# Expert feed-forward of a graph network: weight loads and zeroing during routing, results scattered to node order, merge in linear loads

**Profiler page.** The page is one execution under the profiler, slowest core; times in us unless marked ns, Lnnn a source line. Parts: engine busy times, 40 slices in busy tenths (PEclk is TensorE's granted clock), DMA queues, the critical chain, the costliest instruction groups (busy, mean ns, idle before and its releaser), DMA issues. The chain is left out here.

```text
span 5431.1 us, 86827 instructions
## 1 busy us (share of the span) xinstructions
PE 3664.3 (67%) x14954; PEld 2292.5 (42%) x14955; DVE 3365.2 (62%) x8775; ACT 1713.2 (32%) x5347; POOL 2865.8 (53%) x2394
## 2 busy tenths in 40 slices
PE   0677667677899999550865995666766764049990
PEld 0333322222677777440643563333433434026660
DVE  4555567676999999651445556777777776024443
ACT  1233344343233223110002434555555551001110
POOL 1655488688788888113013326777777731510006
PEclk9888788788999999855558996777677775579995
DMA  8465577677677677705223104444444420431114
GB/s 281 90 109 103 103 120 118 97 117 99 107 107 104 102 102 99 212 30 173 89 86 129 41 18 111 118 120 117 115 115 116 116 61 2 178 134 63 62 57 143
DMA packets 425013, 578.86 MB, mean 107 GB/s; under 512 B 65828, under 2 KB 361083, under 8 KB 422260
## 3 DMA queue, kind: packets, MB, share of 16 engines
q0 software_dynamic: 184000, 280.60, 30.2%
q1 hardware_dynamic: 211176, 245.10, 14.9%
q10 hardware_dynamic: 29664, 51.54, 2.5%
HBM read 321.80 MB, written 256.05 MB: 106 GB/s over the span
## 5 line engine op out<-in xcount | busy, mean ns | idle before, releaser
L355 POOL DMA_INDIRECT agg<-rows,idx x880 | 1524.2, 1732 | 494.9 <-ACT rows L333 266.7
L2625 POOL DMA_INDIRECT ring<-projected,ix x880 | 866.0, 984 | 349.1 <-issue 235.6
L2910 PE MATMUL pa<-weighted,one_hot 128*128 128x264 f32 x1760 | 755.3, 556 | 337.7 <-DVE weighted L2751 326.4
L368 PE MATMUL pr<-XN,mt 128*128 x1760 | 670.1, 470 | 21.2 <-ACT rows L333 0.4
L2910 PEld LDWEIGHTS pa<-weighted,one_hot 128*128 128x128 f32 x1760 | 389.1, 256 | 603.6 <-issue 319.2
L1964 POOL DMA_INDIRECT y_in<-expert_out,expert_row x150 | 143.7, 958 | 857.6 <-PEq L1957 809.1
L339 ACT ACTIVATE mt<-pm 128x128 f32<-128x128 f32 x880 | 242.0, 275 | 754.6 <-PE pm L377 743.3
L2751 DVE TENSOR_TENSOR weighted<-ring,step_weight 128x264 f32<-128x264 f32 x880 | 365.5, 420 | 134.4 <-issue 126.2
L333 ACT ACTIVATE rows<-pr 128x260 f32<-128x260 f32 x880 | 341.0, 387 | 306.4 <-PE pr L368 280.2
L2840 ACT ACTIVATE one_hot<-distance,ones 128x128 f32<-128x128 f32 x880 | 353.4, 402 | 249.2 <-PE pa L2910 228.8
L2760 DVE TENSOR_TENSOR XN<-pa,XN 128x264 f32 x880 | 376.5, 428 | 83.1 <-PE pa L2910 58.0
(11 more groups left out here) (379 smaller groups left out, 6249.2 us busy)
## 6 DMA issues: line engine op xcount, KB each, us to landing
src_rows<-srows SPq DMA_DIRECT2D x110, 512.0 KB
agg<-WS ACTq DMA_DIRECT2D x16, 1625.0 KB, 27.3
agg_in<-agg SPq DMA_DIRECT2D x40, 650.0 KB, 7.1
xi<-expert_in SPq DMA_DIRECT2D x190, 128.0 KB, 2.1
expert_out<-yo ACTq DMA_DIRECT2D x190, 128.0 KB, 1.7
expert_in<-zeros SPq DMA_DIRECT2D x47, 512.0 KB, 5.2
agg<-rows,idx POOLq DMA_INDIRECT x880
ring<-projected,ix POOLq DMA_INDIRECT x880
```

What stands on the lines that cost most here:

```text
L355: pool.indirect_dma_start(out=self.g.agg[a][:, :], out_offset=bass.IndirectOffsetOnAxis(ap=self.IDX[:, h, j:j + 1], axis=0), in_=self.R[:, ...
L368: pe.matmul(self.pr[:, j % 2, 0:GW], self.MT[:, j % 4, :], cut(self.g.XN, at * GW, [1, GW]), start=True, stop=True).then_inc(self.s_r, 1)
L2625: pool.indirect_dma_start(out=RG[:, b, j, :], out_offset=None, in_=flat(g.xp, 0, [XW, NP], [1, XW]), in_offset=bass.IndirectOffsetOnAxis(a ...
L2910: pe.matmul(pa[:, j % 4, 0:AW], OH[:, j % 4, :], PR[:, j % 4, :], start=True, stop=True).then_inc(s_pa, 1)
```

**Starting point.**

| | us |
|---|---|
| median of 3 runs | 5437.14 (5421.52 to 5447.06) |
| the profiled execution's own time | 5432.89 |
| its span in the trace | 5431.1 |
| TensorE busy (granted clock 0.789 in the mean) | 3664.3 |
| VectorE busy | 3365.2 |
| GpSimd busy | 2865.8 |
| scatter to `expert_in`, line 1654, 150 times | 145.4, 969 ns each; 2.4 from issue to landing |
| gather in the merge, line 1964, 150 times | 143.7, 958 ns each; 2.8 from issue to landing |
| first layer: row numbers written / first scatter starts | 2453.76 / 2462.16 |
| first layer: routing, DMA share 0.00 | 2299 to 2432 |
| second layer: routing, DMA share 0.00 | 4525 to 4613 |
| first layer: expert stage, granted clock 0.50 | 2570 to 2822 |

**Task.**

```python
# layer 0: one of 32 experts, hidden size 64
xf = layernorm(x)
idx = argmax(xf @ router_w.T + router_b)
h = relu(xf @ W1[idx] + b1[idx])
x = x + relu(h @ W2[idx] + b2[idx])
# (layer 1's graph and mixing parts stand between)
# layer 1: two of 8 experts, hidden size 512
xf = layernorm(x)
probs = softmax(xf @ gate_w + gate_b)
top2_vals, top2_idx = top_k(probs, 2)
x = x + sum over the two of top2_val * (gelu(xf @ W1[e] + b1[e]) @ W2[e] + b2[e])
```

**Change tried.** Weights: `expert_weights` loads W1 and W2 of the layer (in the first layer b1 and b2 too) while routing runs, into tiles that are held from routing to the experts; the zeroing of `expert_in` is issued behind them in the same block. In the second layer b1 and b2 still load at the start of the expert stage. In the first layer b2 becomes a 65th row of W2, with a row of ones in the transposed hidden tile.

Rows of `expert_in` get a 257th element, the node's row number in `expert_out`, which is now in node order, with 256 spare rows ahead for the padding of steps. In the second layer the numbers are raised by one array's length between the first and the second 50 scatters. Each step of the experts takes the number from its loaded tile on VectorE, and GpSimd stores the step's result by an indirect scatter. The merge loads groups of 5 tiles linearly, two groups in flight, and the output is stored by ScalarE's queue, 5 tiles at a time.

```diff
+XE = D + 1
+TRASH = 2 * P
+def expert_weights(sp, g, w, layer, cfg, fw):
...
+    for c in (0, 1):
+        sp.dma_start(fw.W1[:, :, c, :], w1[:, c * P:(c + 1) * P, :].rearrange("e p h -> p e h")).then_inc(g.s_ffw, 16)
+    if not layer:
+        sp.dma_start(fw.B1[:, :], b1.rearrange("e h -> (e h)").partition_broadcast(P)).then_inc(g.s_ffw, 16)
+    for c in range(HC):
+        sp.dma_start(fw.W2[0:HR, c, :, :], w2[:, c * HR:(c + 1) * HR, :].rearrange("e p d -> p e d")).then_inc(g.s_ffw, 16)
+    if not layer:
+        sp.dma_start(fw.W2[HR:HR + 1, 0, :, :].rearrange("p e d -> p (e d)"),
+                     b2.rearrange("e d -> (e d)").partition_broadcast(1)).then_inc(g.s_ffw, 16)
...
 route_phase, @block.sync
+                expert_weights(sp, g, w, layer, cfg, fw)
+                sp.wait_ge(s_z, 1)
+                for k in range(0, cfg.steps, 4):
+                    m = min(4, cfg.steps - k)
+                    sp.dma_start(flat(g.xe, k * P * XE, [m * XE, P], [1, m * XE]), g.zeros[:, 0:m * XE]).then_inc(g.s_zero, 16)
...
 sort_phase
-                for k in range(0, STEPS_E, 4):
-                    m = min(4, STEPS_E - k)
-                    sp.dma_start(flat(g.xe, k * P * D, [m * D, P], [1, m * D]), g.zeros[:, 0:m * D]).then_inc(s_zero, 16)
...
+                pool.iota(TOKEN[:, :], pattern=[[P, T]], base=TRASH, channel_multiplier=1).then_inc(s_no, 1)
...
                 for j in range(J):
+                    if j % T == 0:
+                        pool.wait_ge(s_id, j // T + 1)
                     pool.indirect_dma_start(
-                        out=flat(g.xe, 0, [D, STEPS_E * P], [1, D]),
+                        out=flat(g.xe, 0, [XE, STEPS_E * P], [1, XE]),
...
+                for k in range(1, TOP):
+                    dve.wait_ge(s_sc, 16 * k * T)
+                    number = cut(XROWS, D, [RW, T])
+                    dve.tensor_scalar(out=number, in0=number, scalar1=float(NP), scalar2=None, op0=ALU.add).then_inc(s_id, 1)
...
 experts_phase, @block.sync
-                for c in (0, 1):
-                    sp.dma_start(cut(g.XN, W1 + c * NE * HID, [HID, NE], [1, HID]),
-                                 w1[:, c * P:(c + 1) * P, :].rearrange("e p h -> p e h")).then_inc(s_w, 16)
...
+                if layer:
+                    sp.dma_start(cut(g.XN, B1, [1, NE * HID]), w.L1_ffn_b1.rearrange("e h -> (e h)").partition_broadcast(P)
                                  ).then_inc(s_w, 16)
+                    sp.dma_start(cut(g.XN, B2, [1, NE * D]), w.L1_ffn_b2.rearrange("e d -> (e d)").partition_broadcast(P)
+                                 ).then_inc(s_w, 16)
...
-                        act.dma_start(flat(g.ye, k * P * D, [D, P], [1, D]), YO[:, u, :]).then_inc(s_o[u], 16)
...
+            @block.gpsimd
+            def _(pool):
+                with pool.Fori(0, TURNS) as i:
+                    for u in (0, 1):
+                        k = i * 2 + u
+                        pool.wait_ge(s_ix, done(k))
+                        pool.wait_ge(s_yo, done(k))
+                        pool.sem_inc(s_gp, 1)
+                        pool.indirect_dma_start(
+                            out=flat(g.ye, 0, [D, ROWS], [1, D]),
+                            out_offset=bass.IndirectOffsetOnAxis(ap=IX[:, u:u + 1], axis=0),
+                            in_=YO[:, u, :], in_offset=None).then_inc(s_o[u], 16)
...
 inputs, outputs on VectorE
+                        dve.tensor_copy(cut(NO, k, [1, 1]), XI[:, u, D:XE]).then_inc(s_no, 1)
...
+                        if again:
+                            dve.wait_ge(s_o[u], 16 * i)
+                        dve.wait_ge(s_no, done(k))
+                        dve.tensor_tensor(out=IX[:, u:u + 1], in0=cut(NO, k, [1, 1]), in1=TR[:, u:u + 1],
+                                          op=ALU.max).then_inc(s_ix, 1)
...
 merge_phase
-                for q in range(J):
-                    if q >= RING:
-                        pool.wait_ge(s_add, q - RING + 1)
-                    j = (q % cfg.top) * T + q // cfg.top
-                    pool.indirect_dma_start(
-                        out=Y[:, q % RING, :], out_offset=None, in_=flat(g.ye, 0, [D, cfg.steps * P], [1, D]),
...
+                for m in range(GROUPS):
+                    if m >= 2:
+                        sp.wait_ge(s_add, (m - 1) * G * TOP)
+                    for k in range(TOP):
+                        sp.dma_start(Y[:, m % 2, k, :, :], flat(g.ye, (TRASH + k * NP + m * G * P) * D, [D, P], [P * D, G], [1, D])
+                                     ).then_inc(s_l[m % 2], 16)
```

More of the change, by code:

```diff
@@ L1448, in _, with route_phase @@
                 dve.wait_ge(s_add, done(T // G - 1))
-def route_phase(nc, g, w, layer, cfg):
+XE = D + 1
+TRASH = 2 * P
+def expert_weights(sp, g, w, layer, cfg, fw):
+    w1, b1, w2, b2 = ((w.L0_ffn_W1, w.L0_ffn_b1, w.L0_ffn_W2, w.L0_ffn_b2) if layer == 0 else
+                      (w.L1_ffn_W1, w.L1_ffn_b1, w.L1_ffn_W2, w.L1_ffn_b2))
+    HR, HC = fw.HR, fw.HC
+    for c in (0, 1):
[7 more added lines that the diff above has]
+                     b2.rearrange("e d -> (e d)").partition_broadcast(1)).then_inc(g.s_ffw, 16)
+def route_phase(nc, g, w, layer, cfg, fw):
     names = ["s_go", "s_xs", "s_keep", "s_xtp", "s_xt", "s_lp", "s_lg", "s_mx", "s_ix", "s_ef", "s_oh", "s_e", "s_sub",
-             "s_ex", "s_sum", "s_ri"]
+             "s_ex", "s_sum", "s_ri", "s_z"]
     with phase(nc, names, ["s_w"]) as (held, sems):
-        (s_go, s_xs, s_keep, s_xtp, s_xt, s_lp, s_lg, s_mx, s_ix, s_ef, s_oh, s_e, s_sub, s_ex, s_sum, s_ri,
+        (s_go, s_xs, s_keep, s_xtp, s_xt, s_lp, s_lg, s_mx, s_ix, s_ef, s_oh, s_e, s_sub, s_ex, s_sum, s_ri, s_z,
          s_w) = sems
@@ L1485, in _ @@
                     dve.sem_inc(s, 2)
+                dve.memset(g.zeros[:, :], 0.0).then_inc(s_z, 1)
                 dve.wait_ge(s_w, 32)
@@ L1605, in sort_phase @@
     names = ["s_up", "s_pw", "s_cn", "s_inc", "s_exc", "s_a", "s_b", "s_pos", "s_row", "s_cmp", "s_le", "s_s",
[L1606 to L1609, removed]
+             "s_tk", "s_ek", "s_er", "s_ei", "s_no", "s_id"]
+    with phase(nc, names) as (held, sems):
+        (s_up, s_pw, s_cn, s_inc, s_exc, s_a, s_b, s_pos, s_row, s_cmp, s_le, s_s, s_tk, s_ek, s_er, s_ei, s_no,
+         s_id) = sems
+        sems.append(g.s_zero)
         s_sc, = pool_sems(nc, ["s_sc"])
@@ L1629, in sort_phase @@
         JN = sb("j_no", [P, J], I32)
+        TOKEN = sb("token_no", [P, T], I32)
         JF = sb("j_f", [P, J])
@@ L1661, in _ @@
             def _(dve):
[L1662 removed]
                 dve.memset(one[:, :], 1.0)
[L1664 removed]
+                dve.memset(A[:, :], 0.0)
                 dve.tensor_scalar(out=up[:, :], in0=g.iota[:, :], scalar1=g.pcol[:, 0:1], scalar2=None,
@@ L1669, in _ @@
                 dve.tensor_copy(JF[:, :], JN[:, :]).then_inc(s_s, 1)
+                dve.wait_ge(s_no, 1)
+                dve.tensor_copy(cut(XROWS, D, [RW, T]), TOKEN[:, :]).then_inc(s_id, 1)
                 dve.wait_ge(s_pw, 2)
@@ L1724, in _, with experts_phase @@
                 pe.matmul(pc[0:1, 0:P], EK[:, :], g.ident[:, :], start=True, stop=True).then_inc(s_er, 1)
[L1727 to L1732, removed]
+def experts_phase(nc, g, w, layer, cfg, fw):
+    names = ["s_go", "s_xp", "s_xt", "s_h", "s_hb", "s_ha", "s_hp", "s_ht", "s_y", "s_yo", "s_no", "s_ix", "s_tr", "s_one", "s_gp"]
+    with phase(nc, names, ["s_w", "s_l0", "s_l1"]) as (held, sems):
+        s_go, s_xp, s_xt, s_h, s_hb, s_ha, s_hp, s_ht, s_y, s_yo, s_no, s_ix, s_tr, s_one, s_gp, s_w, s_l0, s_l1 = sems
+        s_l = (s_l0, s_l1)
+        sems.append(g.s_ffw)
+        s_o = pool_sems(nc, ["s_o0", "s_o1"])
         def sb(name, shape, dt=F32):
@@ L1737, in experts_phase @@
         NE, HID, TURNS = cfg.experts, cfg.hidden, cfg.steps // 2
[L1738 to L1746, removed]
+        HR, HC, HK = fw.HR, fw.HC, fw.HK
+        ROWS = TRASH + cfg.top * NP
+        W1, W2 = fw.W1, fw.W2
+        B1 = 0
+        B2 = NE * HID
+        XI = sb("xi", [P, 2, XE])
         XT = sb("xt", [P, 2, D])
@@ L1749, in experts_phase @@
         HA = sb("ha", [P, 2, HID])
-        HT = sb("ht", [HR, 2, HC * P])
+        HT = sb("ht", [HK, 2, HC * P])
         YO = sb("yo", [P, 2, D])
+        NO = sb("row_no", [P, cfg.steps])
+        IX = sb("row_i", [P, 2], I32)
+        TR = sb("unused_row", [P, 2])
         px = held.enter_context(nc.psum_tensor(own(nc, "px"), [P, 2, 512], F32))
@@ L1755, in experts_phase @@
         py = held.enter_context(nc.psum_tensor(own(nc, "py"), [P, 2, 512], F32))
-        w1, b1, w2, b2 = ((w.L0_ffn_W1, w.L0_ffn_b1, w.L0_ffn_W2, w.L0_ffn_b2) if layer == 0 else
-                          (w.L1_ffn_W1, w.L1_ffn_b1, w.L1_ffn_W2, w.L1_ffn_b2))
-        NWT = 16 * (4 + HC)
+        NWT = 16 * (2 + HC + (0 if layer else 2))
         with nc.Block() as block:
@@ L1786, in _ @@
                 act.sem_inc(s_ha, 2)
-                for s in s_o:
-                    act.sem_inc(s, 16)
```

(164 more changed lines are left out.)

25 lines of the change are left out of this document (7 added, 18 removed).

**Effect.** The kernel now needs 3.1% less time.

The changed kernel takes 5270.82 us (median of 4 runs, 5257.6 to 5279.73) against 5436.03 us (4 runs); the ratio is 0.9693, 95% interval 0.9664 to 0.9721. Forecast were 5278 us, 5245 to 5335. Its profiled execution has a span of 5273.9 us.

A forecast was written before the change was run, and what follows sets the result against it. Transfer waits and GpSimd's gather pace, not arithmetic, were taken to bound the touched stretches. Savings of 8 + 23 + 37 + 25 + 54 + 16 - 4 = 159 us gave 5278 us, 5245 to 5335 with 8 chances in 10.

The forecast's parts named there:

- the three gains that were forecast: Both layers: zeroing out of the sorts (8 + 23 us), weights under routing (37 + 25), faster merges (16 + 54).
- The weights: Start of each expert stage: loads move under routing's idle DMA queues, saving about 37 us (first layer) and 25 (second).
- The zeroing: Before each sort's scatter: GpSimd's wait for zeroing goes, saving about 8 and 26 us, less some 3 in the second layer.
- the raising of the node numbers: Second layer's sort: half of the scatter must land before the numbers are raised, costing some 3 us.
- The merges: Second layer's merge falls from 141 us to 87 at 240 GB/s, 54 less; the first's from 73 to about 57.
- The late end of the scatter: End of each expert stage: GpSimd's result scatter hides, only the last store lands later, costing 2 us a layer.
- The way to slower: Second layer's experts: new stores and VectorE operations open gaps, clock falls to 0.50, some 400 us more; slower had chance 0.03.

**Why the prediction was right.**

The time came out at 5270.8 us where 5278 us was forecast, and the three gains that were forecast are the main causes. That the sum came so close is in part luck. By the traces the merges gave 18 us more than forecast, and the experts gave 12 us that were not forecast at all; against that the late end of the scatters took 14 us more than forecast, and the other terms came out 7 us worse.

**The main cause.** The two feed-forward parts lost 168 us by the traces. The three places that the change aims at gave 181 us: the merges 88.1, the weights 56.5, the earlier start of the scatter into `expert_in` 36.4. The experts gave 12.0 us; the later ends of the expert stages and the longer scatter took 24.8 us back. The merges lost the most: from their first fetch on 22.5 us in the first layer and 65.6 us in the second. With the merge alone put back to one gather of GpSimd per tile and choice, the kernel takes 5351.9 us, 81 us more, although the gathered rows were consecutive; so the linear loads made the gain, and node order was the means to have them. The early weights come next: with them alone put back to the start of the expert stage the kernel takes 5309.2 us, 38 us more, and the gaps there grow by 25.3 and 23.4 us. Last is the early zeroing: with it alone put back into the sort the kernel takes 5303.6 us, 33 us more, and 8.2 and 25.9 us of the two feed-forward parts come back.

**The weights, forecast at 37 + 25 us, measured at 33.2 + 23.3 us.** The forecast let all of the first layer's stall of 42 us go but about 5. The way from the last scatter to the first transpose still holds the scatter's landing, the end of the stage and one load, 12.6 us in all. Nor is the place of the loads all of the 33.2 us: with the weights put back 25.3 us return, and the other 7.9 go with the new form of the loads, b2 as one row among it.

**The zeroing, forecast at 8 us and 26 less 3 us.** The time from routing's last step to the first scatter fell by 9.1 and 27.3 us; the scatter itself became 2.8 and 3.7 us longer. In the second layer 3 us of this had been forecast for the raising of the node numbers, and in the trace the 51st scatter has 2.6 us of idle time ahead of it. In both layers the first scatter takes longer, which was not forecast.

**The merges, forecast at 16 + 54 us: the mis-sized term.** The prediction took the rate of the weight loads, 240 GB/s, for the 19.6 MB of the last merge and came to 87 us. From its first fetch to the end it took 73.1 us, 268 GB/s for the same bytes. In the first layer it took 49.3 us where 57 had been taken, 44 of them for VectorE; VectorE is busy for 39.1 us in the stretch of the changed merge.

**The late end of the scatter, forecast at 2 us a layer, measured at 8.9 and 9.4: the step that failed.** The prediction counted only the later landing of the last store. But a stage that ends on GpSimd's scatter ends late: from the last scatter's end to the next stage's first transfer the changed kernel takes 10.1 us (2778.5 to 2788.6) and 12.6 us (5188.2 to 5200.8), of which 2.4 us is the median landing. With the results stored linearly by ScalarE (as many bytes, but not in node order) the merge's first fetch comes 4.8 and 4.7 us after the last product instead of 14.3 and 16.0, and the kernel takes 5256.9 us. The price stood in the trace of before: its sort ends on the same kind of scatter, at 2525.6 us, and the first weight load was issued at 2533.5. The last scatter of a stage and the first transfer behind it, in the kernel before (sort of the first layer), then in the changed kernel (experts and merge of the first layer, and of the second):

```profile
2524.61 0.97 POOL L1654 DMA_INDIRECT expert_in<-XN,expert_row  x1 [0.30 <-issue]
2533.48 5.27 SPq L1765 DMA_DIRECT2D XN<-in_L_ffn_W_dram  x2
```

```profile
2777.53 0.97 POOL L1832 DMA_INDIRECT expert_out<-yo,row_i  x1 [0.34 <-issue]
2788.64 0.96 SPq L2013 DMA_DIRECT2D y_in<-expert_out  x2
...
5187.20 0.97 POOL L1832 DMA_INDIRECT expert_out<-yo,row_i  x1 [1.37 <-DVE yo L1885]
5200.78 1.53 SPq L2013 DMA_DIRECT2D y_in<-expert_out  x3
```

What the time behind the landing is spent on, the profiles don't show; what it consists of stays open.

**The first layer's experts, forecast unchanged, 11.4 us shorter.** The prediction has no term for this stage; b2 as a 65th row made it shorter. With the product over 64 rows put back alone (and b2 left out) the stage takes 241.9 us instead of 234.4, and TensorE's weight load for it starts 0.33 us late again. The Trainium skill, "TensorEngine Tiling (Array Packing)", section Key Properties, says that a change of the tiling mode drains TensorE; the page lists 64 rows as a mode of its own, and 64 columns too. The gap in this trace, there with 64 rows and gone with 65, agrees for the rows; for the columns the trace shows no such gap, as in the changed kernel the load over 64 columns starts within 0.1 us of the end of the one ahead of it. The other 3.9 us are not settled: with the results stored linearly by ScalarE the stage takes 1.1 us more, so the stores are worth no more than that, and the addition of b2 on VectorE was not tried by itself. The instruction that made it takes 425 ns, and the copy in its place takes 425 ns too.

**The way to slower did not come.** The prediction's was that the new stores open gaps in the second layer's experts and the clock falls. The stage has 453.0 us of TensorE work in 459 us at granted clock 0.99, and took 460.4 us after 461.0.

**What to carry to other kernels.**

Where stages are parted by barriers, look for engines that all stand still behind a transfer at the start of a stage, and for an earlier stage whose DMA share is near zero: here 83 us (48.7 for weights and 34.1 for zeros, by what came back when each was put back) were hidden by issuing the transfers earlier, and routing, under which they run, grew by no more than 0.1 us. If a permutation can be done on the writing side behind long matrix products, the reading side gets linear loads: the scatter of each result was hidden but for its end (the second layer's experts take 460.4 us after 461.0), while the gather of each tile had stood in the open at 1.26 us. Price the end of a stage too: one that ends on a GpSimd scatter gave its successor a start about 10 us later than one that ends on a linear store.

**What the runs showed of the hardware that was not expected.**

- A lone product over 64 rows among products over 128 rows costs TensorE a gap of 0.33 us ahead of its weight loads and one of 0.65 us behind them, at the granted clock of 0.50; with a 65th row neither is over 0.1 us, and 82 steps took 7.5 us less.
- From the end of the last GpSimd scatter to the next stage's first transfer 7.9 to 12.6 us pass in both kernels, for a landing of 2.4 us.
- A gather of 128 rows of 1 KB takes GpSimd 0.95 us and 0.30 us of issue whether the rows are strewn or consecutive.
- The first scatter of each sort is now longer, 3.63 and 2.01 us for about 1.02, when it starts while VectorE compares two operands from SBUF:

```profile
2461.72 3.14 DVE L1716 TENSOR_TENSOR a<-inclusive,last_f 128x1600 f32<-128x1600 f32 x1
2462.08 3.63 POOL L1676 DMA_INDIRECT expert_in<-XN,expert_row  x1 [20.52 <-DVE expert_row L1712]
2464.90 1.82 DVE L1719 TENSOR_REDUCE le<-a 128x50 f32<-128x1600 f32 x1
2466.01 0.99 POOL L1676 DMA_INDIRECT expert_in<-XN,expert_row  x1 [0.30 <-issue]
```

  In this timeline of the changed kernel the scatter ends 0.85 us after that comparison (2464.86 and 2465.71), in the second layer 0.86 us after it (4572.59 and 4573.45), as if its issue had begun only then. The second scatter, beside the reduction that follows, takes 0.99 us as usual. With the zeroing put back into the sort the first scatter comes after the comparison and takes 1.03 and 1.02 us. The Trainium skill, "SBUF — State Buffer", section "SBUF: two separate sides", says that an instruction of VectorE with two operands in SBUF can hold the port pair that it shares with GpSimd for its whole length against work of GpSimd that reads SBUF, and that a DMA of GpSimd waits for its descriptors while GpSimd is locked out of the pair. This trace agrees: from the scatter's start to the end of the comparison it is 2.8 and 1.2 us.
